# Mixture of experts: tokens packed in 35 tiles of 128, weights in a ring read at a register's address, two tables of sums

**Profile.** How to read it: one execution, slowest core, us unless ns; L and a number is a source line. 1 busy time by engine, 2 the same in 40 slices (tenths; PEclk the granted TensorE clock), 3 DMA queues, 4 the chain that set the end, 5 groups by cost and what they waited for, 6 DMA issues and landing times.

```text
span 917.6 us, 15343 instructions
## 1 busy us (share of the span) xinstructions
PE 774.9 (84%) x3814; PEld 408.8 (45%) x3860; DVE 679.6 (74%) x2009; ACT 421.6 (46%) x1110; POOL 519.4 (57%) x525
## 2 busy tenths in 40 slices
PE   0586559999999999999999999998965599999991
PEld 0462234444444444444444444446644466555550
DVE  7599739999999999999999999996745222222220
ACT  0459835555565555656555555554352022221220
POOL 9100077777777777777777777730000357777762
PEclk9998969999999999999999999999977599999996
DMA  9229624333333333333333333440221258988976
GB/s 198 71 89 251 219 80 118 100 99 100 110 111 110 104 99 98 98 103 114 106 111 99 98 98 98 107 95 12 68 90 57 66 143 231 219 221 223 224 171 150
DMA packets 55892, 113.70 MB, mean 124 GB/s; under 512 B 11915, under 2 KB 24415, under 8 KB 55527
## 3 DMA queue, kind: packets, MB, share of 16 engines
q0 software_dynamic: 31472, 72.02, 31.0%
q1 hardware_dynamic: 23833, 41.09, 15.6%
q10 hardware_dynamic: 552, 0.17, 0.1%
HBM read 87.36 MB, written 23.82 MB: 121 GB/s over the span
## 4 chain that ended last, share of the span: by engine, by line
DVE 40%; PE 31%; issue 15%; DVEq 4%; ACT 3%; DMA 2%; SPq 2%; POOL 2%; ACTq 0%; POOLq 0%
PE ps L1470 9%; PE ps L1455 8%; DVE work L994 6%; DVE shared L1002 6%; DVE region L1027 5%; DVE work L1006 5%; DVE work L1000 5%; ACT shared L715 3%; PE ps L1311 2%; DVE shared L1013 2%; PE ps L1297 2%; DVE shared L997 2%; PE ps L1442 2%; DVE onehot L1036 1%; DMA region<-in_edge_attr_dram 1%
## 5 line engine op out<-in xcount | busy, mean ns | idle before, releaser
L1311 PE MATMUL ps<-shared,onehot 128*64 128x256 f32 x1480 | 200.5, 391 | 18.4 <-ACT shared L749 8.7
L1297 PE MATMUL ps<-wf,work 128*128 128x512 f32 x370 | 205.2, 637 | 10.4 <-DVE work L980 7.2
L749 ACT ACTIVATE shared<-shared,work 128x128 f32<-128x128 f32 x555 | 176.7, 390 | 75.7 <-DVE shared L997 75.7
L567 POOL DMA_INDIRECT shared<-node_tab,work x185 | 177.6, 960 | 57.2 <-issue 51.5
L557 POOL DMA_INDIRECT work<-edge_tab,idx x144 | 147.1, 1022 | 55.1 <-issue 30.8
L1311 PEld LDWEIGHTS ps<-shared,onehot 128*64 128x64 f32 x1480 | 93.9, 136 | 155.1 <-issue 131.1
L1027 DVE TENSOR_TENSOR region<-region,ps 128x512 f32 x185 | 124.3, 672 | 0.8 <-DVE region L1027 0.4
L603 POOL DMA_INDIRECT shared<-y_tab,eidx x48 | 48.0, 1001 | 130.7 <-DVE eidx L1166 112.8
L1002 DVE TENSOR_TENSOR shared<-ps,shared 128x384 f32<-128x384 f32 x185 | 100.6, 544 | 0.0
L616 POOL DMA_INDIRECT sum_tab<-shared,sidx x48 | 77.5, 1615 | 40.4 <-DMA sum_tab<-shared,sidx 18.2
L557 POOL DMA_INDIRECT work<-edge_tab,idx_all x41 | 41.6, 1016 | 98.8 <-DVE idx_all L969 86.6
(11 more groups left out here) (232 smaller groups left out, 1131.2 us busy)
## 6 DMA issues: line engine op xcount, KB each, us to landing
we<-in_L_ffn_w_dram SPq DMA_DIRECT2D x32, 512.0 KB, 5.4
region<-zero SPq DMA_DIRECT2D x1, 5120.0 KB, 31.9
shared<-node_tab,work POOLq DMA_INDIRECT x185
out_dram<-sum_tab SPq DMA_DIRECT2D x1, 2500.0 KB, 9.9
edge_tab<-shared SPq DMA_DIRECT2D x1, 2380.0 KB
work<-edge_tab,idx POOLq DMA_INDIRECT x144, 2.5
x<-in_x_dram SPq DMA_DIRECT2D x1, 2240.0 KB
node_tab<-tab_sb SPq DMA_DIRECT2D x10, 224.0 KB
```

The costliest lines, as they stand in the source:

```text
L567: nc.gpsimd.indirect_dma_start(xg[:, slot, :, :].rearrange("p a c -> p (a c)"), None, node_tab, bass.IndirectOffsetOnAxis(ap=rec_u[:, m4, ...
L749: ins = nc.scalar.activation(msg[:, t, 5 + i, :], msg[:, t, 8, :], ACT.Copy, scale=rec[:, m4, t, R_U + i:R_U + i + 1])
L1297: mm(ps[:, t % 2, :], h[:, b, 128 * t:128 * t + 128], wf2[:].rearrange("p g c -> p (g c)"), start=True, stop=False)
L1311: ins = mm(ps[COLS * half:COLS * half + COLS, 2 + t, 256 * part:256 * part + 256], lanes, msg[:, t, 4 * half + 2 * part:4 * half + 2 * par ...
```

**Old kernel.**

| | before |
|---|---|
| measured time, median of 3 | 919.41 us |
| profiled execution: its time / its span | 919.37 us / 917.6 us |
| busy PE / DVE / ACT / POOL | 84% / 74% / 46% / 57% |
| granted TensorE clock over the span | 0.954 |
| 760 to 800 us: PE busy, DMA share, GB/s | 40.00 of 40 us, 0.88, 226 |
| 900 to 918 us: PE busy, DMA share, GB/s | 0.00 of 18 us, 0.69, 178 |
| DMA queue of GpSimd's gathers and scatters | 72.02 MB, 31.0% of 16 engines |
| hardware DMA queue of the other transfers | 41.09 MB, 15.6% of 16 engines |

**Computes.**

```python
x = x + gnn(layernorm(x), src, dst, ...)             # 21250 edges, 1250 nodes
y = layernorm(x)
gates = softmax(y @ w_gating)                        # top 2 of 16, gates normalised
capacity = max(min(n, int(n * 2 * 2.0 / 16)), 4)     # 312 tokens an expert
pos1 = place of the token among its expert's first choices; kept if < capacity
pos2 = place among second choices + kept first choices;     kept if < capacity
hidden = relu(einsum('ebcd,edh->ebch', expert_inputs, w1))
expert_outputs = einsum('ebch,ehd->ebcd', hidden, w2)
x = x + einsum('ebcd,bnec->bnd', expert_outputs, combine)
```

**Patch.** Tokens of all experts are packed one after another: each expert gets the number of tiles of 128 that its count needs, at least one, and the list has room for 35 tiles. Weights go to a ring of 14 slots in one large SBUF tensor (the buffers of earlier stages lie in it too); eleven experts are loaded during the edge and chunk stages, three when the first tile's hidden product is done, two later. For each tile, TensorE reads the slot's column from `at_expert` into a register and uses `big` at that address. Tokens are stationary now and weights move (256 columns, then 512), so the hidden rows are transposed before the second product. GpSimd gathers three tiles ahead, and even and odd tiles are added to two tables, `add_tab[0]` (which holds `x`) and `add_tab[1]` (zeros); at the end both are read back in five groups on 128 partitions, added on VectorE and stored to the output. In the diff below, renamed buffers of earlier stages, declarations and most of the routing arithmetic are cut.

```diff
+TB = 128
+GROUPS = 5
+EMOST = -(-CAP // TB)
+ETILES = (2 * N + NE * (TB - 1)) // TB
+ESLOT = 4 * HID + 2 * D
+ESLOTS = 14
...
-        sum_tab = nc.dram_tensor("sum_tab", [N + CAP, D], F32).ap()
+        add_tab = [nc.dram_tensor(f"add_tab{b}", [N + 128, D], F32).ap() for b in range(2)]
...
+        def flat(tab, n):
+            return tab[0:N, :].rearrange("n d -> (n d)").rearrange("(p g a d) -> p g a d", p=128, g=GROUPS, a=4)[:, n, :, :]
+        def load_back(eng, b):
+            eng.wait_ge(s_added[b], 16 * ((ETILES + 1 - b) // 2))
+            eng.wait_ge(s_eo, EMOST * 10)
+            for n in range(GROUPS):
+                eng.dma_start(back[:, b, n, :, :], flat(add_tab[b], n)).then_inc(s_back[n], 16)
...
+            for e in range(5):
+                sp.wait_ge(s_acc, HALF * (PEEL + 2 * e))
+                load_expert(e)
+                sp.dma_start(flat(add_tab[1], e), zero[:, 0:D // 2].unsqueeze(1).broadcast_to([128, 4, D // 2])[:, :, 0:250]).then_inc(s_sums, 16)
+            for b in range(2):
+                sp.dma_start(add_tab[b][N:N + 128, :], x_in[0:128, :]).then_inc(s_sums, 16)
+            sp.wait_ge(s_acc, TILES)
+            load_expert(13)
             for c in range(NC):
                 sp.wait_ge(s_x1, c + 1)
                 for rows in (slice(0, SPLIT), slice(SPLIT, P)):
-                    sp.dma_start(sum_tab[P * c + rows.start:P * c + rows.stop, :], x[rows, c, :]).then_inc(s_sums, 16)
+                    sp.dma_start(add_tab[0][P * c + rows.start:P * c + rows.stop, :], x[rows, c, :]).then_inc(s_sums, 16)
+                if c % 2 == 1:
+                    sp.wait_ge(s_aggT, c + 1)
+                    load_expert(5 + c // 2)
...
-            for e in range(NE - 2):
-                sp.wait_ge(s_eo, SJ * e + SJ)
-                load_expert(e + 2, e % 2)
-            for b in range(2):
-                sp.wait_ge(s_added[b], 16 * SJ * (NE // 2))
-            sp.dma_start(out.rearrange("(p r) d -> p (r d)", p=125).rearrange("p (a k) -> (p a) k", a=2),
-                         sum_tab[0:N, :].rearrange("(p r) d -> p (r d)", p=125).rearrange("p (a k) -> (p a) k", a=2)
-                         ).then_inc(s_outst, 16)
+            load_back(sp, 0)
+            for n in range(GROUPS):
+                sp.wait_ge(s_total, n + 1)
+                sp.dma_start(flat(out, n), back[:, 0, n, :, :]).then_inc(s_outst, 16)
...
+            def gather_tokens(p):
+                wait_if(pool, s_xdT, p - 2)
+                nc.gpsimd.indirect_dma_start(
+                    xd[:, p % 3, :], None, y_tab,
+                    bass.IndirectOffsetOnAxis(ap=eidx[:, p:p + 1], axis=0)).then_inc(s_xdin[p % 3], 16)
+            def add_rows(p, b):
+                pool.wait_ge(s_yo, p + 1)
+                wait_if(pool, s_added[b], 16 * (p // 2))
+                nc.gpsimd.indirect_dma_start(
+                    add_tab[b], bass.IndirectOffsetOnAxis(ap=sidx[:, p:p + 1], axis=0),
+                    yo[:, b, :], None, compute_op=ALU.add).then_inc(s_added[b], 16)
...
+            for p in range(ETILES):
+                if p + 3 < ETILES:
+                    gather_tokens(p + 3)
+                add_rows(p, p % 2)
...
+            def tokens_T(p):
+                pe.wait_ge(s_xdin[p % 3], 16 * (p // 3 + 1))
+                wait_if(pe, s_xdTsb, p - 1)
+                for m in range(4):
+                    ins = nc.tensor.transpose(ps[:, p % 2, C * m:C * m + C], xd[:, p % 3, C * m:C * m + C], ident[:])
+                ins.then_inc(s_xdT, 1)
+            def hidden_of(p):
+                if p < NE:
+                    pe.wait_ge(s_we[p], 32)
+                pe.wait_ge(s_xdTsb, p + 1)
+                wait_if(pe, s_hs, p - 1)
+                at = nc.values_load_multi_w_load_instructions(
+                    at_expert[0:1, p:p + 1], engines=[mybir.EngineType.PE], min_val=EBASE,
+                    max_val=EBASE + ESLOT * (ESLOTS - 1), skip_runtime_bounds_check_because=EWITHIN)[1][0]
+                for m in range(4):
+                    ins = mm(ps[:, 2 + p % 2, 0:HID], xdT[:, p % 2, C * m:C * m + C], big[:, bass.ds(at + HID * m, HID)],
+                             start=m == 0, stop=m == 3)
+                ins.then_inc(s_hid, 1)
+                return at
...
+            for p in range(ETILES):
+                at_next = hidden_of(p + 1) if p + 1 < ETILES else None
+                if p + 2 < ETILES:
+                    tokens_T(p + 2)
+                outs(p, at)
+                if p + 1 < ETILES:
+                    hidden_T(p + 1)
+                at = at_next
```

More of the change, by code:

```diff
@@ L57 @@
 CAP = min(N, N * 4 // NE)
-SJ = 3
-SP = CAP // SJ
 HID = 256
+TB = 128
[4 more added lines that the diff above has]
+ESLOTS = 14
+EBASE = 3584 - ESLOT
+EWITHIN = "a place in the ring of experts' weights, worked out from a count of at most 15"
 LN2 = float(np.log(2.0))
@@ L64 @@
 Y1 = float(np.sqrt(3.0 / (4.0 * np.pi)))
-assert REST == 1 and TILES <= WIDE and (HALVES - PEEL - LAST) % 4 == 0 and SLOTCOLS == WIDE and STEPS % 2 == 0 and CAP % SJ == 0 and TILES < 256 and EC < 256
+assert REST == 1 and TILES <= WIDE and (HALVES - PEEL - LAST) % 4 == 0 and SLOTCOLS == WIDE and STEPS % 2 == 0 and TILES < 256 and EC < 256
+assert ESLOT == 2048 and EMOST * 2 <= ESLOTS
 assert all((2 * n * 1049 >> 17) == 2 * n // P for n in range(N))
@@ L117, in build, with part_of_big @@
         y_tab = nc.dram_tensor("y_tab", [N, D], F32).ap()
-        sum_tab = nc.dram_tensor("sum_tab", [N + CAP, D], F32).ap()
+        add_tab = [nc.dram_tensor(f"add_tab{b}", [N + 128, D], F32).ap() for b in range(2)]
         iota_f = sb("iota_f", [128, 256])
-        edge_w = sb("edge_w", [P, EC])
+        EARLY = EC * (REC + 4 + 3) + KS * (128 + 2 * WIDE)
+        ROWS = 3 * ESLOT + 3 * D + 2 * D + 2 * D
+        big = sb("big", [128, EBASE + 11 * ESLOT + max(EARLY, ROWS)])
+        def part_of_big(first, count):
+            return big[:, first:first + count]
+        work = part_of_big(0, EBASE + ESLOT)
+        front = carve(part_of_big(EBASE + ESLOT, 3 * ESLOT))
+        region = part_of_big(EBASE + 6 * ESLOT, 5 * ESLOT)
+        shared = part_of_big(EBASE + 11 * ESLOT, max(EARLY, ROWS))
+        edge_w = front(P, [EC])
         part_f = sb("part_f", [128, 1])
@@ L158, in build @@
         xT = sb("xT", [128, 2, 4 * P])
-        tab_sb = sb("tab_sb", [P, 2, D])
-        region = sb("region", [128, NB * 4 * C])
-        agg = region[:].rearrange("p (b m) -> p b m", b=NB)
+        tab_sb = front(P, [2, D])
+        assert NB * 4 * C == 5 * ESLOT
+        agg = region.rearrange("p (b m) -> p b m", b=NB)
         o = 0
@@ L171, in build @@
         assert o + NB * EC <= NB * 4 * C
-        work = sb("work", [128, 3584])
         bin_reset = carve(work)(P, [NB, EC])
[L174 to L182, removed]
+        ev = front(P, [EC, 3])
+        ew = front(P, [EC])
+        src_i = front(P, [EC], I32)
+        dst_i = front(P, [EC], I32)
+        srcf = front(P, [EC])
+        bucketf = front(P, [EC])
+        lane_f = front(P, [EC])
+        lane_half = front(P, [EC])
+        tile_f = front(P, [EC])
         cnt = sb("cnt", [P, 8, NB])
         cnt_i = sb("cnt_i", [P, NB], I32)
-        shared = sb("shared", [128, EC * (REC + 4 + 3) + KS * (128 + 2 * WIDE)])
         early = carve(shared)
@@ L228, in build @@
         masks = late(P, [2, NC + 1, NE], BF16)
[L229 to L236, removed]
-        cp1 = sb("cp1", [P, NC])
[L238 to L245, removed]
+        elane_oh = late(P, [2, NC, 128])
+        etile_oh = late(P, [2, NC, 2, ETILES])
+        small = carve(part_of_big(0, EBASE))
+        etile_eq = small(P, [2, NC, ETILES])
+        kept = small(P, [2, NE])
+        tiles_i = small(P, [2, NE], I32)
+        tiles_f = small(P, [3, NE])
+        place_i = small(P, [3, 2, NC], I32)
+        place = small(P, [2, 2, NC])
+        before = small(1, [2, ETILES])
+        cp1 = sb("cp1", [P, NC])
+        eidx_f = sb("eidx_f", [128, 2, ETILES])
+        eidx = sb("eidx", [128, ETILES], U32)
+        egate = sb("egate", [128, ETILES])
+        spare_i = sb("spare_i", [128, ETILES], I32)
+        sidx = sb("sidx", [128, ETILES], U32)
+        at_expert = sb("at_expert", [1, ETILES], I32)
+        rows = carve(part_of_big(EBASE + 14 * ESLOT, ROWS - 3 * ESLOT))
+        xd = rows(128, [3, D])
+        yo = rows(128, [2, D])
+        xdT = rows(128, [2, D])
+        hidden_rows = carve(part_of_big(0, EBASE))
+        hs = hidden_rows(128, [2, HID])
+        hT = hidden_rows(128, [2, 2, 128])
+        back = carve(region)(128, [2, GROUPS, 4, 250])
         ps = ctx.enter_context(nc.psum_tensor("ps", [128, 8, 512], F32))
@@ L341, in build @@
         s_eidx = sem("s_eidx")
-        s_we = [sem(f"s_we{b}") for b in range(2)]
-        s_xdin = [sem(f"s_xdin{b}") for b in range(2)]
+        s_we = [sem(f"s_we{e}") for e in range(NE)]
+        s_xdin = [sem(f"s_xdin{b}") for b in range(3)]
         s_xdT = sem("s_xdT")
@@ L348, in build @@
```

(192 more changed lines are left out.)

99 lines of the change are left out of this document (50 added, 49 removed).

**Predicted.** The prediction took TensorE to bound the expert stage, its work there running without a gap. It summed 919.4 us, less 15, plus 12.5, to about 917 us, range 906 to 930.

**Outcome.** Change in run time: +2.0%.

The changed kernel takes 939.72 us (median; 935.94 to 941.72), the kernel before 919.14 us beside it: a ratio of 1.0201, with a 95% interval of 1.0171 to 1.023. It is about 2% slower; the interval lies wholly above 1 and has the 2% mark inside it. The profiled execution took 941.72 us, its span is 940.0 us.

What follows compares the result with a forecast made beforehand.

Steps and rivals of the forecast that it cites:

- What TensorE's work costs: Expert stage: a tile of 128 tokens costs TensorE 4.10 us; 35 tiles are 143.5 us, 23 us less.
- The gather behind the scatter: Expert stage: gather p + 4 lands about 7.1 us after tile p's products, TensorE asks after 6.0; 4.37 us a tile.
- the first tile's longer way: Start of the expert stage: with a longer routing chain, it takes back the some 2.6 us of sooner start.
- the sooner start: Start of the expert stage: waiting for one gather and not three starts it some 2.6 us sooner.
- The other side that was named: Expert stage: register read holds TensorE's sequencer or gathers land later; 4.7 us a tile, about 930 us; slower overall given 0.37.
- The tail: End of the kernel: 5,000 KB read and 2,500 KB written, where 2,500 KB were copied, cost 12 to 16 us more.
- The 253 KB/us: Tail: rate from the old 2,500 KB copy in 9.9 us; at it the new tail takes 29.6 us, about 20 more.
- The odd table's reads: Tail: the odd table's last scatter is one tile ahead, so its reads start 4 us sooner.
- The stages ahead: Before the experts: loading eleven experts ahead costs the edge stage up to 2 us; a longer routing chain offsets a sooner start.
- the longer routing chain: Before the expert stage: with a longer way through the first tile, it takes back the some 2.6 us of sooner start.
- The sum: Whole kernel: 919.4 - 15 + 12.5, about 917 us.

**Why the prediction was wrong.**

**Main cause.** The forecast was 917 us, in a range of 906 to 930, and the time is 939.7 us, against 919.1 us for the kernel before. The expert stage is held by a loop, not by TensorE's work: the gather of a tile is issued behind the scatter of the tile four before it, lands about 7.3 us (6.9 to 7.9) after that tile's products, and in TensorE's program order its transposes stand in front of products that don't need them. With the gather alone issued one place earlier, in front of that scatter, the kernel took 915.3 us, 24 us less, and the stage fell from 178.2 to 155.1 us. With it issued behind the next scatter, one place later, it took 1149.5 us, and TensorE waited at every tile and not at every second.

**What TensorE's work costs: right.** A tile of 128 tokens was put at 4.10 us, and the trace has 1.72 + 1.72 + 0.44 + 0.22 = 4.10 us. Only with the gather issued earlier does this work set the pace; a tile then took 4.10 us at first and about 4.3 us from 785 us on, where the hidden products, which use the register's address, took some 0.2 us more; why stays open.

**The gather behind the scatter: right mechanism, wrong loop length.** The prediction named this wait and put it at 7.1 us against 6.0 us of slack, 1.1 us more for a round of four tiles, hence 4.37 us a tile. The size of the wait was nearly right: the gather landed 7.3 us after the products in the steady part. The step that failed is the length of the loop. It closes over two tiles, not four: the transposes of tile p + 4 hold up the products of tile p + 2, which stand right behind them in program order, and the scatter of tile p + 2 is late in turn. So the whole excess falls on two tiles. By the prediction's own 1.1 us that is 4.65 us a tile; with the wait as measured and 0.2 us more for transposes behind a wait it is 4.9 us, and 4.87 us was measured over four tiles of the steady part. The stage was forecast at 153 us and took 178 us. Of these 25 us, some 18 are the step (34 steps of 4.90 us on average and not 4.37, the later landings while weights arrived included), and some 7 the first tile, whose products ended 11.5 us after the first transposes; the prediction had named the first tile's longer way, but priced it only against the sooner start.

**The other side that was named.** The prediction had 4.7 us a tile and about 930 us, if the gathers land later or the register read holds TensorE. By the median the gathers landed as before, 4.4 us after issue against 4.3, and later (5.4 to 7.0 us) only for some while weights arrived; TensorE's waits lay ahead of the transposes and not ahead of the products with the register's address. The outcome lay beyond it, because the loop was mis-counted.

**The tail: smaller than forecast.** 12 to 16 us more were expected, and it grew from 18.5 to 27.3 us, 8.8 us more. The 253 KB/us that the sum used came from the time between issue and landing of one copy, start and landing included; in its middle, from 909 to 916 us, the old copy moved 297 GB/s, and the new reads moved 342 GB/s. The odd table's reads started 2.7 us ahead of the even one's, where 4 us were expected. Two tables also pay inside the stage. With one table and a copy from DRAM to DRAM the tail was 21.3 us, but each scatter waited for the one before, 5.9 us a tile, and the kernel took 955.2 us.

**The stages ahead: underrated.** Up to 2 us were expected for the edge stage, and the longer routing chain was to be paid for by needing one gather and not three. The edge stage took 5.0 us more, 3.6 us of it in one wait of VectorE for a gather that took 8.4 us to land beside the first expert's weights. Behind the norm's statistics the list of rows came another 6.7 us later: 2.7 us up to the counts, 1.9 us for the longer chain on VectorE, and 2.1 us because the 40 products that invert the list took 8.82 and not 6.71 us, at a granted clock of 0.50 against 0.55. The sooner start after the first gather gave back 3.5 us. Part of this differs from one execution to the next: two kernels with the same code up to here read the list at 726.3 and 728.6 us, not at 729.9. With the loads moved out of the edge stage it ended at 629.3 us, and the kernel still took 939.8 us: the list of rows came at 726.2 us, no sooner than in other kernels that load early, and TensorE waited 7.5 us for the first gather, behind the weights (4.6 us with the loads made early).

The balance of the two profiled spans: 4.6 us up to the statistics, 6.7 up to the list, 3.5 back, 5.8 in the experts, 8.8 in the tail make the 22.4 us.

**The sum didn't follow its own steps.** It took 15 us off and put 12.5 us on. The steps give 14 us off for the stage, 12 to 16 us on for the tail and up to 2 us for the edge stage: 917.4 to 923.4 us, some 3 us above the forecast in the middle.

**What to carry to other kernels.**

Follow a wait until it meets the engine it came from, and count the loop in that engine's program order: an instruction that waits holds up all behind it, also work whose inputs are there. The period is the latency of the whole loop divided by the tiles between the release and the first work held up (here two), not by the four tiles from a scatter to the tile whose gather stands behind it. A gather whose buffer is already free should be issued ahead of a scatter that still waits for a result; here that one place was worth 24 us.

A prefetch into an idle stretch isn't free if small dependent transfers share the engines with it, and a tail is to be priced with the rate in the middle of a transfer, its start and landing added once.

**What was not expected of the hardware.**

- Reads of the two tables into 128 partitions and the stores moved 342 GB/s (915.7 to 926.5 us) and 315 GB/s (926.5 to 940 us), where the copy from DRAM to DRAM moved 297 GB/s in its middle. So three times the bytes took 24.4 us against 10.3 us.
- With the gather behind the scatter, TensorE waited 4 to 6 us at every tile; the granted clock was 0.75 to 0.79 from 800 to 1,100 us, and the products behind a wait took 3.61 us and not 1.88 us. In the changed kernel, with waits of 0.8 to 1.5 us at every second tile, the clock was 1.00 from 800 to 880 us.
- With experts' weights arriving (DMA share 0.99 from 740 to 760 us, in the kernel with the earlier gather), a scatter needed 9.24 us to land, where the median was 4.8 us in the same kernel.
